# Moving the fourth pair of maximum matmuls of each attention round behind the weighted values

**Trace summary.** How to read it: one execution, slowest core, us unless ns; L and a number is a source line. 1 busy time by engine, 2 the same in 40 slices (tenths; PEclk the granted TensorE clock), 3 DMA queues, 4 the chain that set the end, 5 groups by cost and what they waited for, 6 DMA issues and landing times.

```text
span 3409.1 us, 53379 instructions
## 1 busy us (share of the span) xinstructions
PE 3282.6 (96%) x17904; PEld 1767.8 (52%) x17904; DVE 2610.2 (77%) x5570; ACT 1779.8 (52%) x2231; POOL 2266.3 (66%) x1679
## 2 busy tenths in 40 slices
PE   5998999999999999999999999999999999999996
PEld 4674555544555555545555555554455555555542
DVE  6887887777778778776878768786778778777783
ACT  4774445554554555554554555554554555555543
POOL 3224776676767766676767767676766767676773
PEclk7999999999999999999999999999999999999998
DMA  2223222211222212221222222221122212322120
GB/s 91 83 65 109 52 54 75 80 52 42 55 81 74 50 44 80 77 56 44 56 78 73 50 50 65 87 58 48 47 80 69 56 47 68 86 63 56 40 66 19
DMA packets 334674, 215.30 MB, mean 63 GB/s; under 512 B 178808, under 2 KB 279288, under 8 KB 333368
## 3 DMA queue, kind: packets, MB, share of 16 engines
q1 hardware_dynamic: 324896, 177.27, 20.4%
q10 hardware_dynamic: 9504, 34.61, 2.5%
HBM read 173.68 MB, written 37.03 MB: 62 GB/s over the span
## 4 chain that ended last, share of the span: by engine, by line
PE 86%; DVE 5%; ACT 4%; POOL 3%; issue 2%; DMA 1%; SPq 0%; ACTq 0%; POOLq 0%; DVEq 0%
PE sc L584 27%; PE pv L598 26%; PE mxp L568 10%; PE sc L545 8%; PE sc L616 3%; PE sc L606 2%; PE sc L623 2%; PE sc L630 2%; POOL acc L1215 1%; DVE q_lo L1067 1%; ACT q_hi L835 1%; PE sc L556 1%; PE sc L648 1%; PE sc L653 1%; DVE k_lo L1064 1%
## 5 line engine op out<-in xcount | busy, mean ns | idle before, releaser
L1215 POOL TENSOR_TENSOR acc<-acc,probs 128x512 f32<-128x512 f32 x1024 | 1426.2, 1399 | 491.5 <-ACT probs L884 392.0
L1077 DVE CUSTOM_DVE_ANT_0 junk<-mxp,c_all 128x512 f32<-128x512 f32 x2048 | 1326.4, 687 | 380.9 <-PE mxp L568 377.9
L884 ACT ACTIVATE probs<-sc 128x1024 f32<-128x1024 f32 x1024 | 1051.5, 1028 | 435.7 <-PE sc L584 371.7
L598 PE MATMUL pv<-probs,v_slot 128*64 128x512 f32 x4096 | 935.4, 598 | 0.0
L1096 DVE TENSOR_TENSOR acc<-acc,probs 128x512 f32<-128x512 f32 x512 | 779.6, 1523 | 64.2 <-POOL acc L1208 22.4
L1208 POOL TENSOR_TENSOR acc<-probs 128x512 f32<-128x512 f32 x256 | 324.7, 1290 | 348.0 <-ACT probs L884 348.0
L598 PEld LDWEIGHTS pv<-probs,v_slot 128*64 128x64 f32 x4096 | 271.3, 136 | 501.6 <-issue 499.1
L568 PE MATMUL mxp<-k_hi,q_hi 64*128 64x512 f32 x2048 | 481.9, 464 | 0.0
L584 PE MATMUL sc<-q_hi,k_hi 64*128 64x512 f32 x2048 | 444.4, 425 | 28.3 <-DVE k_lo L1064 13.9
L584 PE MATMUL sc<-q_row,k_row 64*128 64x512 f32 x2048 | 411.9, 391 | 9.1 <-DMA q_row<-m_hi 9.1
L584 PE MATMUL sc<-q_hi,k_lo 64*128 64x512 f32 x2048 | 411.4, 392 | 0.0
(11 more groups left out here) (197 smaller groups left out, 3403.5 us busy)
## 6 DMA issues: line engine op xcount, KB each, us to landing
c_all<-c_scratch SPq DMA_DIRECT2D x128, 512.0 KB, 4.0
v_scratch<-st_val ACTq DMA_DIRECT2D x64, 512.0 KB, 2.6
v_slot<-v_scratch SPq DMA_DIRECT2D x128, 256.0 KB, 3.6
rb<-reciprocal_scratch SPq DMA_DIRECT2D x128, 256.0 KB, 4.1
q_row<-m_hi SPq DMA_DIRECT2D x1024, 0.5 KB, 2.0
w_raw<-in_W_qkv SPq DMA_DIRECT2D x64, 128.0 KB, 2.8
hid<-route_scratch SPq DMA_DIRECT2D x8, 1024.0 KB, 7.0
w_raw<-in_W_r SPq DMA_DIRECT2D x64, 64.0 KB, 2.7
```

The source lines that it names most:

```text
L598: last = nc.tensor.matmul(pv[64 * h:64 * h + 64, :], v_slot[:, s, kt, 64 * h:64 * h + 64], probs[:, i, h, :], start=(kt == 0), stop=(kt == 7))
L884: nc.scalar.activation(probs[:, step % 4, :, :], sc[:, r:r + 2, :], ACT.Exp, scale=SCALE).then_inc(exp_done, 1)
L1077: nc.vector.tensor_tensor_reduce(junk[:, (at + h) % 3, :], mxp[:, (at + h) % 3, :], c_all[:, h, c * HALF:(c + 1) * HALF], -1.0, 3.0e38, AL ...
L1215: nc.gpsimd.tensor_tensor(acc[:, n % 2, half, h, :], acc[:, n % 2, half, h, :], probs[:, i, h, :], ALU.add).then_inc(add_done[half][h], 1)
```

**Starting point.**

| what | value |
|---|---|
| time, median of 3 | 3407.29 us (3404.62 to 3409.88) |
| the profiled execution: time, span | 3410.85 us, 3409.1 us |
| TensorE busy | 3282.6 us, 96% of the span |
| VectorE busy | 2610.2 us, 77% |
| GpSimd busy | 2266.3 us, 66% |
| ScalarE busy | 1779.8 us, 52% |
| mean granted TensorE clock | 0.985 |
| TensorE's share of the chain that ended last | 86% |

**Reference program.**

```python
AC = jnp.einsum('bqhd,bkhd->bhqk', q + u, k)
BD = jnp.einsum('bqhd,khd->bhqk', q + v, kr)
prob = jax.nn.softmax((AC + BD) * inv_sqrt_d, axis=-1)
vec = jnp.einsum('bhqk,bkhd->bqhd', prob, val).reshape(b, s_len, H * DH)
h = layer_norm(h + vec @ W_o[i], ln1_g[i], ln1_b[i])
```

**Patch.** In TensorE's program the first three pairs of a round stay behind their score steps, and the fourth is issued behind `weighted_values`, ahead of the chunks. In VectorE's program the reductions of the fourth pair come behind the two additions of `head0_sums` instead of ahead of them.

```diff
                         scores(n, 4 * r + i)
-                        if i < len(pairs):
+                        if i < len(pairs[:3]):
                             max_pair(*pairs[i])
                     weighted_values(n, r)
+                    if len(pairs) > 3:
+                        max_pair(*pairs[3])
                     chunks = chunks_of(n, r)
...
                     if r == 1 and n:
                         reciprocals(n - 1)
-                    for m, t in pairs[2:]:
+                    for m, t in pairs[2:3]:
                         max_reduce(m, t)
                     head0_sums(n, r)
+                    for m, t in pairs[3:]:
+                        max_reduce(m, t)
```

**Forecast.** TensorE sets the pace, busy 96% of the span. Per round 0.44 us added less 0.37 saved, about 0.06 us in 253 rounds, some 14 us longer: 3421 us, range 3380 to 3452; slower 0.56, same 0.18, faster 0.26.

**Effect.** Run time stayed within half a per cent, up by 0.38%.

| | before | with the change |
|---|---|---|
| time, median of 6 | 3407.50 us | 3420.49 us (3419.29 to 3421.90) |
| span of the profiled execution | 3409.1 us | 3418.9 us |
| TensorE busy | 3282.6 us | 3298.0 us |
| VectorE busy | 2610.2 us | 2600.2 us |

The ratio is 1.0038, with a 95% interval of 1.0025 to 1.0051: 13 us slower. The two profiled executions differ by less, 9.8 us in span: that of before was one of its slower ones (3410.85 us), and that of after happened to be 2.3 us shorter ahead of the first round, where the programs are the same.

The account below looks back on a forecast made before the run.

Parts of the forecast that it names:

- 0.44 us less 0.37: TensorE, each of 253 rounds: cost of the fourth pair behind the values less its saving in the score phase, about 0.06 us.
- Its 0.37, an estimate: Score phase: average saving per round without the fourth pair, 0.40 us in one round, less where waits for VectorE are shorter.
- the way to a gain that the forecast named: Behind the values: pair costs only its bare 0.23 us, weights loading beside neighbours; 0.15 us gained a round, about 3370 us; faster 0.26.
- the three banks of the maxima: Banks of mxp: VectorE's only way to TensorE, since a pair waits until earlier reductions have freed a bank.
- The step that failed, VectorE's lateness: VectorE's two reductions, 1.37 us, behind the additions: low parts delayed little, residual additions about 0.15 us, neither holding TensorE for long.
- 0.07 of the 0.40 us: Last score matmul to values: part of the 0.40 us saved that is the pair's wait for VectorE.

**Why the prediction was right, and where it was right by balance.**

The forecast was 3421 us, slower; the change took 3420.49 us against 3407.50.

**The main cause** is TensorE's price for the fourth pair in its new place. Measured as medians over 250 rounds, the pair behind the values costs 0.43 us, while its removal from the score phase saves 0.37 us (0.40 in the second round of a unit). The difference, 0.06 us a round and 0.03 in the second, is 13.1 us in all; with only VectorE's order changed these medians stayed where they were. About 6 us of the 13.1 pass in waits that TensorE had anyway (below), so some 7 us of the loss are this price, and the rest is VectorE's order, 5.6 us in the trace of the change. The run times agree that the two are of about equal size: with the change left out only in the rounds where VectorE is late, and in the rounds ahead of them, the kernel took 9 us more than before; with the change only there, 9 us more too.

The forecast had reckoned 0.44 us less 0.37. That is 0.07 us, or 18 us over 253 rounds; it wrote 0.06 and some 14 us, so the last step to 3421 is rounding. Its 0.37, an estimate, is what was measured.

**Why the pair is dear there.** It stands alone between matmuls of other tile shapes (the values use half the columns, the projection all 128 rows), and the weights on either side of a change of shape are not loaded ahead: in all 1146 changes of shape in the trace after, the weight load starts at most 0.03 us ahead of its matmul, against 0.23 us in the median between equal shapes. After the change the projection's weight load and its matmul begin together, 0.43 us behind the pair's, while the next load runs ahead of its matmul:

```profile
1666.37 0.19 PEld L568 LDWEIGHTS mxp<-k_hi,q_hi 64*128 64x128 f32 x2 [0.81 <-issue]
1666.80 0.19 PEld L545 LDWEIGHTS sc<-h_hi,w_hi 128*128 128x128 f32 x1 [0.25 <-issue]
1666.91 0.19 PEld L545 LDWEIGHTS sc<-h_lo,w_hi 128*128 128x128 f32 x1
```

With the pair issued twice in a row the second one cost 0.23 us: 0.20 of the 0.43 us is the passage, not the matmuls. This also settles the way to a gain that the forecast named (the pair at its bare 0.23 us, 3370 us): that price holds only beside a neighbour of the same shape. The Trainium skill says of this, in "TensorE: Matmul & The Clock Gate", section "Step-by-step: what each phase is for", that weight loads are pulled ahead of running matmuls when their row groups don't conflict or the background buffer takes them. The trace agrees within one tile shape and shows no such load across a change of shape.

**What the forecast had wrong: VectorE.** It held that VectorE reaches TensorE only through the three banks of the maxima, and expected the low parts of the projections and the residual additions to come little later and not to hold TensorE for long. In ordinary rounds that came true. In seven rounds of the whole it failed: there GpSimd, busy with the layer normalisation and with splitting the projection's weights, is late with the sums that VectorE's additions build on; the two reductions now queued behind those additions push the query's low part and the residual additions back, and the scores wait for both (in one of the seven, 0.34 us at the low part and 0.32 us at the residual additions). That is 5.6 us with the whole change. With only VectorE's order changed the kernel took 3416.21 us, 8 us more than before, 6.9 us of it in those seven rounds; with the whole change made only in them and in the rounds ahead of them, it took 3416.72 us, 9 us more.

**What else it missed: a give-back of about the same size.** Two other rounds of these stages became shorter, 7.3 us in all. About 6.2 us of that is the change: TensorE had waited there for ScalarE's normalisation, and the pair's 0.43 us now pass in that wait (0.81 us before, 0.37 after). The other 1.05 us come from a stretch of lower clock that lengthened one of these rounds in the trace before and not in the one after. The step that failed, VectorE's lateness, is balanced by the give-back, and so the sum came out to the microsecond. That is luck: it could as well have missed by 6.

**What the saving consists of.** The forecast put 0.07 of the 0.40 us down to the wait for VectorE. It is more: with the pair's matmuls left out of the score phase and the wait kept, score to values still took 0.51 to 0.54 us in three of four rounds, against 0.33 without either. So 0.18 to 0.21 us is the wait with what follows it; the sum of the term was right, its parts were not.

**What to carry to other kernels.**

Price a small matmul by its neighbours: where it stands between other tile shapes, its own start to the start of what follows is what counts (0.43 us here, where 0.23 us is paid between equals), and such pairs of neighbours can be found elsewhere in the same trace before anything is built. Whatever is queued behind an instruction that waits for a third engine inherits the lateness of that engine, as the two reductions and the low part did here behind additions that waited 1.86 us for GpSimd; look for the rounds where it is late, since a median over all rounds shows nothing of it. Sums over all rounds hide losses and give-backs that cancel, so compare round by round.

**What the runs showed of the hardware that was not expected.**

A wait on TensorE that was over before the next matmuls were due still delayed them. With the fourth pair's matmuls left out of the score phase and only its wait for VectorE kept, the reduction waited for was over 0.21 to 0.24 us behind the start of the last score matmul, and without the wait the values start 0.33 us behind it. Yet they started 0.30 us behind the reduction's end in the first three rounds of a unit, 0.51 to 0.54 us behind the last score, and 0.15 us behind it in the fourth (medians over 253 rounds). One of them, TensorE, then VectorE:

```profile
1608.02 0.40 PE L588 MATMUL sc<-q_row,k_row 64*128 64x512 f32 x2
1608.52 3.65 PE L602 MATMUL pv<-probs,v_slot 128*64 128x512 f32 x16
```

```profile
1608.13 0.08 DVE L1081 DVE_READ_ACCUMULATOR2_ANT mx<- 128x1 f32 x1
```

Why 0.30 us, and only 0.15 in the fourth round, the runs don't show.
